# 64-byte starts for the on-chip buffers, and the output bias moved from TensorE to VectorE, in a fused attention and expert-layer kernel

## The chip, the cores and the metric

One core of a Trainium2 chip runs the whole kernel as one program. The metric is the device time in microseconds, lower is better. Matmuls run on TensorE (PE; PEld is its weight load), element-wise work on VectorE (DVE), ScalarE (ACT) and GpSimd (POOL), and DMA is issued from the queues of SyncE (SP), ACT and POOL.

## What is computed

The input x has 2048 rows of 512 values. After a layer norm, the rows go through attention (16 query heads, 4 key/value heads, head size 128, causal) and, side by side, through an expert layer (32 experts, 6 per token, at most 192 tokens per expert). The two results are multiplied.

```python
def reference(x, ...):
    xn = layernorm(x)
    q, k, v = xn @ Wq + bq, xn @ Wk + bk, xn @ Wv + bv      # then rope on q and k
    s = softmax(mask(q @ k.T / sqrt(16))) @ v               # per head
    s = s @ Wo + bo                                          # 2048 to 512 columns
    logits = xn @ gate_w.T                                   # top 6 of 32 experts
    routed = sum over the 6 of weight * down(silu(gate(xn)) * up(xn))
    shared = sd(clip(silu(sg(xn)) * su(xn)))
    return x + s * silu(routed + shared)
```

## The kernel before

All matmuls work on float32 values that are split in two float32r parts, a high and a low one. `three_passes` (lines 75 to 79) is one product: high by high (L77), high by low (L78), low by high (L79). In the names that the profile shows for a matmul, the moving operand stands first and the stationary one second: `wo_hi,left` streams `wo_hi` past weights that were loaded from `left`.

The program has these stages, one after the other, with some overlap at their seams:

- `project`: layer norm, transposes (L554), gate logits, value rows (`values`, 16 tiles, each with one bias matmul L581), routing, then 20 heads of q and k (`head`, twelve matmuls for each of four column groups) and the shared expert. The stationary operands of the heads are `w_hi`/`w_lo`, the moving ones `xt_hi`/`xt_lo`.
- `attend`: for each key/value head, four query heads. Scores (L1041 to L1043, stationary `left`/`bands`, moving `right`/`bands`), exponentials on ACT, transposes of the probabilities (L1064), and their product with the values (L77 to L79, stationary `bands`, moving `pt_hi`/`pt_lo`). Groups of three split matmuls and groups of up to four transposes take turns on PE.
- `experts`: 32 experts. Each has 16 pairs of gate/up matmuls (L1353, L1355), eight transposes of gathered tokens (L1131) and twelve down matmuls (L77 to L79, stationary `in_hi`/`in_lo`, moving `bands`). 1 MB and 0.5 MB of weights are loaded for each.
- `combine`: 16 tiles of 128 tokens. For each, PE multiplies the 16 heads' outputs with Wo: one bias matmul (L1555: 2 rows of ones by two rows that hold the high and low part of bo), then 48 split matmuls into one of four PSUM banks.

In `combine` a tile t goes like this. ACT rounds the heads of tile t+2 as soon as PE is done with tile t (`round_heads`, L1408, waits for `s_done`). DVE then makes their low part (`rest_of_heads`, L1497), blends the six expert rows of tile t (`blend`, six times L1506), hands the slots of tile t+2 to POOL (`next_slots`, L1513 and L1514), and ends the tile (`finish`, L1520 and L1523): it multiplies the PSUM bank with the gate that ACT has made (L1483), adds x, and SP stores the result. POOL answers the slots with a small operation (`tick`, L1093) and six gathers (L1475). PE starts tile t when `rest_of_heads` of t is done and the bank is free (L1553 to L1555).

The sequence on each engine is the order of the program text; nothing is reordered by a planner.

Where the buffers begin follows from the order and sizes of their declarations: each begins at the next multiple of 32 bytes in every partition. In this kernel `one_r` begins at byte 20000, which is 32 past a multiple of 64, and so do all that follow up to `right`, whose size is 8200 bytes: `bo_parts`, `pair_raw`, `rows_raw`, `xn`, `t2`, `swapped_and_raw`, and later in the same place `bands`, `left`, `right`. What follows begins at multiples of 64: `xt_hi`, `xt_lo`, `wv_hi`, `wv_lo`, `w_hi`, `w_lo`, `inter_hi` in the first stage, `prob`, `pt_hi`, `pt_lo` in attention, `et`, `in_hi`, `in_lo`, `dn_raw`, `wo_hi`, `wo_lo` and `result` later. The slices that matmuls take out of a buffer begin at multiples of 64 from its start.

The row of bo is made in `project`: two copies are loaded on ACT's queue (L274), and POOL splits them in five steps after the transposes (L239 to L241).

Of the kernel before, what the change touches and what calls it, by code (L numbers as in the profile page):

```python
# [19 lines left out]
F32 = mybir.dt.float32  # L20
F32R = mybir.dt.float32r
# [3 lines left out]
ALU = mybir.AluOpType  # L25
AX = mybir.AxisListType

P = 128
T, C = 2048, 512
HEADS, KV, HD = 16, 4, 128  # L30
# [3 lines left out]
NT, NC = T // P, C // P  # L34
# [47 lines left out]
def project(nc, ins, d, keep, block):  # L82

    with ExitStack() as ctx:
        sb = lambda n, s, dt=F32: ctx.enter_context(nc.sbuf_tensor(n, s, dt))
        sem = keep["semaphore"]
# [9 lines left out]
        bv, bv_parts = sb("bv_rows", [2, C]), sb("bv_parts", [2, C], F32R)  # L96
        one_r = keep["one_r"]
        bo, bo_parts = sb("bo_rows", [2, C]), keep["bo_parts"]
        top_row = sb("top_row", [2, C])
# [34 lines left out]
        x_half_loaded, gw_loaded, bias_chain = sem("x_half_loaded"), sem("gw_loaded"), sem("bias_chain")  # L134
        gw_ready, one_ready = sem("gw_ready"), sem("one_ready")
        const_loaded, small_loaded, wv_loaded, rope_loaded, tok_loaded = (
            sem(n) for n in ("const_loaded", "small_loaded", "wv_loaded", "rope_loaded", "tok_loaded"))
        var_ready, sd_ready, xn_ready, xn_stored = (sem(n) for n in ("var_ready", "sd_ready", "xn_ready", "xn_stored"))
        chain, parts_ready = sem("chain"), sem("parts_ready")
# [76 lines left out]
        def _(pool):  # L216
            pool.memset(zero_u[:, :], 0).then_inc(zero_ready, 1)

            pool.wait_ge(const_loaded, 16)
            pool.wait_ge(small_loaded, 48)  # L220
            first, second, unit = (cst[0:2, C_ID + k:C_ID + k + 1].to_broadcast([2, C]) for k in (0, 1, C_ONES - C_ID))
# [16 lines left out]
            bias_rows(bv, top_row, bv_parts)  # L238
            pool.wait_ge(xt_ready, NT)  # L239
            pool.wait_ge(parts_ready, 1)  # L240
            bias_rows(bo, top_row, bo_parts)  # L241
            pool.wait_ge(tok_loaded, 16)
# [28 lines left out]
        def _(act):  # L271
            act.dma_start(gw[:, :, :], ins["gate_w"]).then_inc(gw_loaded, 16)
            act.dma_start(bv[:, :], ins["bv"].rearrange("a c -> (a c)").partition_broadcast(2)).then_inc(small_loaded, 16)
            act.dma_start(bo[:, :], ins["bo"].rearrange("a c -> (a c)").partition_broadcast(2)).then_inc(small_loaded, 16)  # L274
            act.dma_start(ebias[:, :], ins["ebias"].partition_broadcast(P)).then_inc(small_loaded, 16)
# [73 lines left out]
            for g in range(NG):  # L349
                if g + 1 < NG:  # L350
                    silu(g + 1)
                for r in range(4):
                    t = 4 * g + r
# [7 lines left out]
        def _(dve):  # L361
# [95 lines left out]
            score = ra  # L457
            dve.wait_ge(small_loaded, 48)
            link(v.tensor_tensor(rb, score, ebias[:, :].unsqueeze(1).to_broadcast([P, NT, E]), ALU.add))
# [87 lines left out]
        def _(pe):  # L547
# [99 lines left out]
    return {"turned": rot_ready, "row_stored": row_stored, "scattered": scattered, "xn_stored": xn_stored, "wv_ready": wv_ready,  # L647
            "shared_ready": shared_ready, "down_psum": down_psum, "down_evicted": down_evicted}


def attention_parts(nc, keep):

    with ExitStack() as ctx:
        sb = lambda n, s, dt=F32: ctx.enter_context(nc.sbuf_tensor(n, s, dt))
        m = {"prob": sb("prob", [P, HU * TG])}
        m |= {n: sb(n, [P, PRING, TG], F32R) for n in ("pt_hi", "pt_lo")}
        m |= {n: sb(n, [P, 2, TG]) for n in ("inv_cols", "head_out")}
        m |= {"mask": sb("mask", [P, TG]), "chunk_min": sb("chunk_min", [P, NRING, 4]), "row_min": sb("row_min", [P, NRING]),
              "chunk_sum": sb("chunk_sum", [P, NG, 4, NG])}
        m |= {n: sb(n, [P, NG, 4]) for n in ("row_sum", "inv_sum")}  # L660
    return m
# [434 lines left out]
def expert_parts(nc, keep):  # L1096
# [10 lines left out]
    with ExitStack() as ctx:  # L1107
        sb = lambda n, s, dt=F32: ctx.enter_context(nc.sbuf_tensor(n, s, dt))
        m |= {"dn_raw": sb("dn_raw", [P, 2, NI, C]), "et": sb("et", [P, 2, NC, 2, CAP], F32R), "sums": sb("sums", [P, 2, 2, NI * CAP]),
              "low": sb("low", [P, 2, NI, CAP])}  # L1110
        m |= {n: sb(n, [P, 2, NI * CAP]) for n in ("silu", "inner")}
        m |= {n: sb(n, [P, 2, NI, CAP], F32R) for n in ("in_hi", "in_lo")}
        m |= {"rows_out": sb("rows_out", [HALF, 2, 2, C]), "wo_raw": sb("wo_raw", [P, 1, C])}
        m |= {n: sb(n, [P, HEADS, C], F32R) for n in ("wo_hi", "wo_lo")}
# [273 lines left out]
def mix_parts(nc, keep):  # L1388
# [8 lines left out]
    with ExitStack() as ctx:  # L1397
        sb = lambda n, s, dt=F32: ctx.enter_context(nc.sbuf_tensor(n, s, dt))
        m["chosen"] = sb("chosen", [P, 2, K, C])
        m |= {n: sb(n, [P, 2, C]) for n in ("mixed", "gate", "result")}  # L1400
# [12 lines left out]

def combine(nc, ins, d, keep, out, block, mlp, m):

# [76 lines left out]
    def _(dve):  # L1492
# [23 lines left out]
        def finish(t, b, bank):  # L1516
            dve.wait_ge(s_done, t + 1 + CR)
            dve.wait_ge(written[b], 8 * (t - b) + 16)
            dve.wait_ge(gate_ready, t + 1)
            v.tensor_tensor(result[:, b, :], p_s[:, bank, :], gate[:, b, :], ALU.mult).then_inc(end_chain, 1)  # L1520
            dve.wait_ge(x_loaded[b], 8 * (t - b) + 16)
            dve.wait_ge(end_chain, t + 1)
            v.tensor_tensor(result[:, b, :], result[:, b, :], x[:, b, :], ALU.add).then_inc(result_ready, 1)  # L1523

        def step(t, q, ahead):
            if ahead:
                rest_of_heads(t + 2, q % 2)
            blend(t, q % 2)
            if ahead:
                next_slots(t + 2, q % 2)  # L1530
            finish(t, q % 2, q)
        dve.sem_inc(o_ready, CR)
        dve.sem_inc(result_ready, BANKS)
# [14 lines left out]
    @block.tensor  # L1548
    def _(pe):
        with pe.Fori(0, NT // BANKS) as i:  # L1550
            for q in range(BANKS):
                t, b = BANKS * i + q, q % 2
                pe.wait_ge(o_ready, t + 1 + CR)  # L1553
                pe.wait_ge(result_ready, t + 1)
                nc.tensor.matmul(p_s[:, q, :], keep["one_r"][:, :], keep["bo_parts"][:, :], start=True, stop=False)  # L1555
                for h in range(HEADS):
                    last = three_passes(nc, p_s[:, q, :], o_hi[b][:, h, :], o_lo[b][:, h, :],
                                        wo_hi[:, h, :], wo_lo[:, h, :], False, h == HEADS - 1)
                last.then_inc(s_done, 1)


def build(nc, ins, out):
# [10 lines left out]
    with ExitStack() as ctx:  # L1573
        sb = lambda n, s, dt=F32: ctx.enter_context(nc.sbuf_tensor(n, s, dt))
        keep = {"cst": sb("cst", [P, C_END]), "slot": sb("slot", [P, K, NT], U32), "weight": sb("weight", [P, K, NT]),
                "slot_now": sb("slot_now", [P, 2, K], U32), "weight_now": sb("weight_now", [P, 2, K]), "tick": sb("tick", [1, 1]),
                "index": sb("index", [HALF, 2 * E], U32)}
        keep |= {n: sb(n, [2, w], F32R) for n, w in (("one_r", P), ("bo_parts", C))}
        keep |= {"pair_raw": sb("pair_raw", [P, 2, NG * TG]), "rows_raw": sb("rows_raw", [P, NT * HD]),
# [8 lines left out]
        experts(nc, ins, d, keep, block, early, attention, mlp, mix)  # L1588
        combine(nc, ins, d, keep, out, block, mlp, mix)

# [52 lines left out]
```

## Time and profile before

| | |
|---|---|
| time, median of 3 runs | 1920.8 us (1920.01 to 1923.45) |
| the profiled execution | 1923.72 us, span 1921.8 us |
| mean granted TensorE clock | 0.996 |
| PE busy | 1853.5 us (96% of the span) |
| DVE / ACT / POOL busy | 1462.7 / 1135.9 / 711.0 us |
| DMA | 230.17 MB |

The span is the time from the first to the last instruction; the rest of the execution's time lies around it. Matmuls are pipelined and their ends are modelled, so the time that a matmul costs is read from the distance of its start to the next one's start, not from its duration alone.

### The profile page before, as it was taken

The numbers are of one execution on the slowest core, as the hardware profiler recorded it, in microseconds if no ns is written. First come the engines' busy times: TensorE is split into PE (matmuls) and PEld (weight loads), VectorE is DVE, ScalarE is ACT, GpSimd is POOL, SyncE is SP. The second block draws the span as 40 slices with busy tenths as digits, with TensorE's granted clock in tenths as the row PEclk, the third lists the DMA queues.
The fourth block names the chain that finished last, engine by engine and source line by source line (L and its number), as shares of the span: only waits on it lengthen the run. The fifth ranks groups of instructions, "written<-read, shape, count | busy, mean of one in ns | idle before, by whom it ended". The sixth has DMA issues, their size and how long they took to land.

```text
span 1921.8 us, 31238 instructions
## 1 busy us (share of the span) xinstructions
PE 1853.5 (96%) x10050; PEld 1543.8 (80%) x10050; DVE 1462.7 (76%) x2777; ACT 1135.9 (59%) x2413; POOL 711.0 (37%) x541
## 2 busy tenths in 40 slices
PE   6999999999999999999999999999999999999998
PEld 3678888778888878888888888788878888887776
DVE  7787787378888788888788887888876676666776
ACT  2345554266776676766676766666765777761221
POOL 1157721432110521212421105212116777547775
PEclk9999999999999999999999999999999999999999
DMA  6243333411221111211212211111315999987742
GB/s 238 94 129 118 121 119 107 140 63 43 74 69 46 50 56 45 86 53 39 61 39 78 67 47 53 52 49 34 94 56 171 310 307 304 311 275 267 277 166 81
DMA packets 139112, 230.17 MB, mean 120 GB/s; under 512 B 29937, under 2 KB 71025, under 8 KB 132472
## 3 DMA queue, kind: packets, MB, share of 16 engines
q1 hardware_dynamic: 61280, 137.22, 21.3%
q10 hardware_dynamic: 62872, 66.31, 10.9%
q0 software_dynamic: 14848, 25.26, 4.3%
q8 instruction: 58, 0.95, 0.2%
q14 instruction: 54, 0.44, 0.1%
HBM read 173.97 MB, written 67.31 MB: 126 GB/s over the span
## 4 chain that ended last, share of the span: by engine, by line
PE 83%; DVE 7%; DMA 5%; ACT 2%; issue 2%; POOL 0%; ACTq 0%; DVEq 0%; POOLq 0%; SPq 0%
PE banks L77 17%; PE banks L79 16%; PE banks L78 16%; PE banks L1064 11%; PE banks L1041 6%; PE banks L1043 6%; PE banks L1042 6%; PE banks L1353 4%; DVE head_out L1017 3%; DMA dn_raw<-in_wdn 2%; DMA inv_cols<-inverse_sums 2%; PE banks L1355 2%; PE banks L1131 1%; DMA rows_raw<-xn_rows,index 1%; DVE chunk_min L975 0%
## 5 line engine op out<-in xcount | busy, mean ns | idle before, releaser
L918 ACT ACTIVATE pt_hi<-banks 128x512 fp32r<-128x512 f32 (+3 forms) x640 | 342.4, 535 | 281.3 <-PE banks L1064 276.6
L999 DVE TENSOR_TENSOR pt_lo<-banks,pt_hi 128x512 fp32r<-128x512 f32 (+3 forms) x640 | 389.7, 609 | 107.3 <-ACT pt_hi L918 100.2
L904 ACT ACTIVATE prob<-banks,row_min 128x512 f32<-128x512 f32 (+3 forms) x640 | 397.2, 621 | 45.8 <-DVE row_min L992 33.7
L1064 PE MATMUL banks<-cst,prob 128*128 128x128 f32 x2176 | 342.8, 273 | 0.6 <-DVE pt_lo L999 0.6
L1064 PEld LDWEIGHTS banks<-cst,prob 128*128 128x128 f32 x2176 | 270.5, 141 | 59.4 <-DVE pt_lo L999 4.2
L811 POOL TENSOR_TENSOR left<-pair_raw,cst 128x512 fp32r<-128x512 f32 x64 | 83.3, 1302 | 616.4 <-PE banks L1043 606.1
L77 PE MATMUL banks<-pt_hi,bands 128*128 128x512 f32 (+3 forms) x640 | 284.7, 445 | 21.0 <-DVE head_out L1017 20.4
L975 DVE TENSOR_REDUCE chunk_min<-banks 128x1 f32<-128x512 f32 (+1 forms) x384 | 251.6, 655 | 44.8 <-PE banks L1043 29.0
L1041 PE MATMUL banks<-right,left 128*128 128x512 f32 (+3 forms) x640 | 238.3, 372 | 7.7 <-ACT prob L904 7.2
L79 PE MATMUL banks<-pt_hi,bands 128*128 128x512 f32 (+3 forms) x640 | 233.6, 365 | 0.0
L78 PE MATMUL banks<-pt_lo,bands 128*128 128x512 f32 (+3 forms) x640 | 233.6, 365 | 0.0
L1043 PE MATMUL banks<-right,bands 128*128 128x512 f32 (+3 forms) x640 | 232.5, 363 | 0.0
L1042 PE MATMUL banks<-bands,left 128*128 128x512 f32 (+3 forms) x640 | 230.9, 361 | 0.0
L77 PEld LDWEIGHTS banks<-pt_hi,bands 128*128 128x128 f32 x640 | 121.4, 190 | 38.7 <-DVE head_out L1017 35.2
L1041 PEld LDWEIGHTS banks<-right,left 128*128 128x128 f32 x640 | 120.4, 188 | 35.7 <-ACT prob L904 15.7
L1475 POOL DMA_INDIRECT chosen<-expert_rows,slot_now x96 | 128.3, 1336 | 31.6 <-issue 30.9
L79 PEld LDWEIGHTS banks<-pt_hi,bands 128*128 128x128 f32 x640 | 120.5, 188 | 19.3
L1042 PEld LDWEIGHTS banks<-bands,left 128*128 128x128 f32 x640 | 120.6, 188 | 18.4
L1043 PEld LDWEIGHTS banks<-right,bands 128*128 128x128 f32 x640 | 120.4, 188 | 18.1
L247 POOL DMA_INDIRECT slot_token<-tok,scat x96 | 103.9, 1082 | 80.7 <-DVE scat L493 51.7
L1355 PE MATMUL banks<-et,bands 128*128 128x192 f32 x512 | 129.1, 252 | 0.0
L904 ACT ACTIVATION_READ_ACCUMULATOR prob<-banks,row_min 128x1 f32 x640 | 128.9, 201 | 0.0
(220 smaller groups left out, 3826.0 us busy)
## 6 DMA issues: line engine op xcount, KB each, us to landing
pair_raw<-in_wgu SPq DMA_DIRECT2D x32, 1024.0 KB, 8.1
qk_heads<-t SPq DMA_DIRECT2D x80, 256.0 KB, 2.5
pair_raw<-qk_heads SPq DMA_DIRECT2D x80, 256.0 KB, 3.4
inv_cols<-inverse_sums ACTq DMA_DIRECT2D x64, 256.0 KB, 3.1
o_heads<-head_out ACTq DMA_DIRECT2D x64, 256.0 KB, 2.4
pair_raw<-o_heads SPq DMA_DIRECT2D x16, 1024.0 KB, 4.9
dn_raw<-in_wdn ACTq DMA_DIRECT2D x30, 512.0 KB, 6.8
expert_rows<-rows_out ACTq DMA_DIRECT2D x32, 384.0 KB, 4.4
```

Of the source, the lines that this page charges most:

```text
L77: nc.tensor.matmul(out, a_hi, b_hi, start=first, stop=False)
L78: nc.tensor.matmul(out, a_hi, b_lo, start=False, stop=False)
L79: return nc.tensor.matmul(out, a_lo, b_hi, start=False, stop=last)
L904: nc.scalar.activation(prob[:, at:at + w], p_s[:, m % SRING, 0:w], ACT.Exp, bias=row_min[:, row % NRING:row % NRING + 1], scale=-1.0, accu ...
L918: nc.scalar.activation(pt_hi[:, m % PRING, x:TG], p_t[:, m % TRING, x:TG], ACT.Copy)\
L975: v.tensor_reduce(part, s, AX.X, ALU.min).then_inc(min_chain, 1)
L999: v.tensor_tensor(pt_lo[:, m % PRING, x:TG], p_t[:, m % TRING, x:TG], pt_hi[:, m % PRING, x:TG].bitcast(F32), ALU.subtract).then_inc(pt_re ...
L1041: nc.tensor.matmul(out, q_hi[:, a], k_hi[:, keys], start=True, stop=False)
L1042: nc.tensor.matmul(out, q_hi[:, a], k_lo[:, keys], start=False, stop=False)
L1043: nc.tensor.matmul(out, q_lo[:, a], k_hi[:, keys], start=False, stop=True).then_inc(scores_ready, 1)
L1064: last = nc.tensor.transpose(p_t[:, m % TRING, i * P:(i + 1) * P], prob[:, at:at + P], ident)
L1355: last = nc.tensor.matmul(bank[:, 0:CAP], gu_lo[b][:, c, w], et[:, b, c, 0, :], start=False, stop=c == NC - 1)
```

## The change

Every buffer is declared with a start at a multiple of 64 bytes. The row of bo is loaded to all 128 partitions (`bias_row`, 128x512) and stays there; VectorE adds it in `finish` ahead of the multiplication, so the multiplication now reads SBUF where it read PSUM. The bias matmul L1555 is gone, and the first head's first matmul opens the PSUM group. POOL no longer splits the two rows of bo. `one_r` moves into the first stage, where the value rows still use it.

```diff
-        sb = lambda n, s, dt=F32: ctx.enter_context(nc.sbuf_tensor(n, s, dt))
+        sb = lambda n, s, dt=F32: ctx.enter_context(nc.sbuf_tensor(n, s, dt, align_bytes=64))
...
-        one_r = keep["one_r"]
-        bo, bo_parts = sb("bo_rows", [2, C]), keep["bo_parts"]
+        one_r = sb("one_r", [2, P], F32R)
...
-            pool.wait_ge(small_loaded, 48)
+            pool.wait_ge(small_loaded, 32)
...
             bias_rows(bv, top_row, bv_parts)
-            pool.wait_ge(xt_ready, NT)
-            pool.wait_ge(parts_ready, 1)
-            bias_rows(bo, top_row, bo_parts)
...
-            act.dma_start(bo[:, :], ins["bo"].rearrange("a c -> (a c)").partition_broadcast(2)).then_inc(small_loaded, 16)
+            act.dma_start(keep["bias_row"][:, :], ins["bo"].rearrange("a c -> (a c)").partition_broadcast(P)).then_inc(bias_loaded, 16)
...
-            dve.wait_ge(small_loaded, 48)
+            dve.wait_ge(small_loaded, 32)
...
             dve.wait_ge(written[b], 8 * (t - b) + 16)
+            v.tensor_tensor(result[:, b, :], p_s[:, bank, :], keep["bias_row"][:, :], ALU.add).then_inc(end_chain, 1)
             dve.wait_ge(gate_ready, t + 1)
-            v.tensor_tensor(result[:, b, :], p_s[:, bank, :], gate[:, b, :], ALU.mult).then_inc(end_chain, 1)
+            dve.wait_ge(end_chain, 2 * t + 1)
+            v.tensor_tensor(result[:, b, :], result[:, b, :], gate[:, b, :], ALU.mult).then_inc(end_chain, 1)
             dve.wait_ge(x_loaded[b], 8 * (t - b) + 16)
-            dve.wait_ge(end_chain, t + 1)
+            dve.wait_ge(end_chain, 2 * t + 2)
             v.tensor_tensor(result[:, b, :], result[:, b, :], x[:, b, :], ALU.add).then_inc(result_ready, 1)
...
+        dve.wait_ge(early["bias_loaded"], 16)
         dve.sem_inc(o_ready, CR)
...
-                nc.tensor.matmul(p_s[:, q, :], keep["one_r"][:, :], keep["bo_parts"][:, :], start=True, stop=False)
                 for h in range(HEADS):
                     last = three_passes(nc, p_s[:, q, :], o_hi[b][:, h, :], o_lo[b][:, h, :],
-                                        wo_hi[:, h, :], wo_lo[:, h, :], False, h == HEADS - 1)
+                                        wo_hi[:, h, :], wo_lo[:, h, :], h == 0, h == HEADS - 1)
...
-        keep |= {n: sb(n, [2, w], F32R) for n, w in (("one_r", P), ("bo_parts", C))}
+        keep["bias_row"] = sb("bias_row", [P, C])
```

The first line pair stands at five places, for all buffers of all stages. With it `bands`, `left`, `right`, `pair_raw`, `rows_raw` and `xn` begin at multiples of 64, and the others still do.

## Rows read from the trace of the kernel before

**Rows 1.** The page: the span, and the chain that ended last, by engine.
```profile
span 1921.8 us, 31238 instructions
...
PE 83%; DVE 7%; DMA 5%; ACT 2%; issue 2%; POOL 0%; ACTq 0%; DVEq 0%; POOLq 0%; SPq 0%
```
**Rows 2.** Busy time in stretches: attention, then the experts (stretch, length, engines).
```profile
440.00:1465.00 1025.00, 997.90 (x5816) 846.50 (x5815) 822.31 (x1770) 705.45 (x1832) 234.25 (x175) 1.00 0.20 58
1465.00:1725.00 260.00, 254.02 (x1629) 226.31 (x1628) 179.12 (x222) 190.21 (x206) 173.81 (x106) 0.99 0.88 296
```
**Rows 3.** Groups by shape, PE, 120 to 365 us (heads): busy us, mean ns.
```profile
L78 PE MATMUL banks<-xt_lo,w_hi 128*128 128x512 f32 x297 | 115.5, 389 | 0.0
```
**Rows 4.** Timeline of PE in the heads, first and last of 52 (start, us).
```profile
200.05 0.39 PE L77 MATMUL banks<-xt_hi,w_hi 128*128 128x512 f32 x1
...
211.61 0.39 PE L77 MATMUL banks<-xt_hi,w_hi 128*128 128x512 f32 x1
```
**Rows 5.** Timeline of PE in the last stage: one tile, its middle left out.
```profile
1796.88 0.39 PE L79 MATMUL banks<-wo_hi,bands 128*128 128x512 f32 x1
1797.20 0.50 PE L1555 MATMUL banks<-bo_parts,one_r 2*128 2x512 f32 x1
1797.63 0.50 PE L77 MATMUL banks<-wo_hi,left 128*128 128x512 f32 x1
...
1798.20 0.39 PE L79 MATMUL banks<-wo_hi,bands 128*128 128x512 f32 x1
...
1807.30 0.40 PE L79 MATMUL banks<-wo_hi,bands 128*128 128x512 f32 x1
...
1809.01 0.50 PE L1555 MATMUL banks<-bo_parts,one_r 2*128 2x512 f32 x1
```
**Rows 6.** Groups by shape, whole span: 512 columns wide in attention.
```profile
L78 PE MATMUL banks<-pt_lo,bands 128*128 128x512 f32 x448 | 176.5, 394 | 0.0
...
L1043 PE MATMUL banks<-right,bands 128*128 128x512 f32 x400 | 158.5, 396 | 0.0
```
**Rows 7.** Groups by shape, whole span: two of the experts' groups.
```profile
L1355 PE MATMUL banks<-et,bands 128*128 128x192 f32 x512 | 129.1, 252 | 0.0
...
L78 PE MATMUL banks<-bands,in_hi 128*96 128x512 f32 x128 | 50.4, 394 | 0.0
```
**Rows 8.** Chain of waits at the end (start, us, what).
```profile
1891.81 1.93 ACT right L1408
...
1916.92 0.64 ACT gate L1483
```
**Rows 9.** Timeline of DVE, one tile of the last stage: its first and last operation.
```profile
1811.07 2.29 DVE L1497 TENSOR_TENSOR bands<-pair_raw,left 128x2048 fp32r<-128x2048 f32 x1 [2.74 <-ACT left L1408]
...
1819.39 0.69 DVE L1523 TENSOR_TENSOR result<-result,rows_raw 128x512 f32<-128x512 f32 x1
```
**Rows 10.** Timeline of POOL in the last stage.
```profile
1764.79 0.18 POOL L1093 TENSOR_TENSOR tick<-cst 1x1 f32<-1x1 f32 x1
...
1793.74 1.28 POOL L1475 DMA_INDIRECT chosen<-expert_rows,slot_now  x1 [0.31 <-issue]
...
1811.56 2.67 POOL L1475 DMA_INDIRECT chosen<-expert_rows,slot_now  x1 [0.30 <-issue]
...
1818.60 0.18 POOL L1093 TENSOR_TENSOR tick<-cst 1x1 f32<-1x1 f32 x1 [1.34 <-DVE slot_now L1514]
1819.33 1.04 POOL L1475 DMA_INDIRECT chosen<-expert_rows,slot_now  x1 [0.55 <-issue]
```
**Rows 11.** Timeline of POOL in the first stage.
```profile
10.16 1.21 POOL L227 TENSOR_TENSOR bv_parts<-bv_rows,cst 2x512 fp32r<-2x512 f32 x1 [9.26 <-DMA ebias<-in_ebias]
...
111.20 1.56 POOL L247 DMA_INDIRECT slot_token<-tok,scat  x1 [51.74 <-DVE scat L493]
```
**Rows 12.** DMA issues: the nearest load of one row to 128 partitions.
```profile
inv_cols<-inverse_sums ACTq DMA_DIRECT2D x64, 256.0 KB, 3.1
```
**Rows 13.** Groups by line, DVE, last stage: the multiplication of the finish.
```profile
L1520 DVE TENSOR_TENSOR result<-banks,gate 128x512 f32<-128x512 f32 x16 | 11.1, 692 | 5.4 <-ACT gate L1483 5.4
```

More of the change, by code:

```diff
@@ L134, in project @@
         x_half_loaded, gw_loaded, bias_chain = sem("x_half_loaded"), sem("gw_loaded"), sem("bias_chain")
-        gw_ready, one_ready = sem("gw_ready"), sem("one_ready")
+        gw_ready, one_ready, bias_loaded = sem("gw_ready"), sem("one_ready"), sem("bias_loaded")
         const_loaded, small_loaded, wv_loaded, rope_loaded, tok_loaded = (
@@ L647, in project @@
     return {"turned": rot_ready, "row_stored": row_stored, "scattered": scattered, "xn_stored": xn_stored, "wv_ready": wv_ready,
-            "shared_ready": shared_ready, "down_psum": down_psum, "down_evicted": down_evicted}
+            "shared_ready": shared_ready, "down_psum": down_psum, "down_evicted": down_evicted, "bias_loaded": bias_loaded}
 def attention_parts(nc, keep):
     with ExitStack() as ctx:
-        sb = lambda n, s, dt=F32: ctx.enter_context(nc.sbuf_tensor(n, s, dt))
+        sb = lambda n, s, dt=F32: ctx.enter_context(nc.sbuf_tensor(n, s, dt, align_bytes=64))
         m = {"prob": sb("prob", [P, HU * TG])}
@@ L1107, in expert_parts @@
     with ExitStack() as ctx:
-        sb = lambda n, s, dt=F32: ctx.enter_context(nc.sbuf_tensor(n, s, dt))
+        sb = lambda n, s, dt=F32: ctx.enter_context(nc.sbuf_tensor(n, s, dt, align_bytes=64))
         m |= {"dn_raw": sb("dn_raw", [P, 2, NI, C]), "et": sb("et", [P, 2, NC, 2, CAP], F32R), "sums": sb("sums", [P, 2, 2, NI * CAP]),
@@ L1397, in mix_parts @@
     with ExitStack() as ctx:
-        sb = lambda n, s, dt=F32: ctx.enter_context(nc.sbuf_tensor(n, s, dt))
+        sb = lambda n, s, dt=F32: ctx.enter_context(nc.sbuf_tensor(n, s, dt, align_bytes=64))
         m["chosen"] = sb("chosen", [P, 2, K, C])
@@ L1411, in mix_parts, with combine @@
     return m
-def combine(nc, ins, d, keep, out, block, mlp, m):
+def combine(nc, ins, d, keep, out, block, early, mlp, m):
     o_raw, shared, x, o_hi, o_lo, chosen, mixed, gate, result = (
@@ L1573, in build @@
     with ExitStack() as ctx:
-        sb = lambda n, s, dt=F32: ctx.enter_context(nc.sbuf_tensor(n, s, dt))
+        sb = lambda n, s, dt=F32: ctx.enter_context(nc.sbuf_tensor(n, s, dt, align_bytes=64))
         keep = {"cst": sb("cst", [P, C_END]), "slot": sb("slot", [P, K, NT], U32), "weight": sb("weight", [P, K, NT]),
@@ L1588, in build @@
         experts(nc, ins, d, keep, block, early, attention, mlp, mix)
-        combine(nc, ins, d, keep, out, block, mlp, mix)
+        combine(nc, ins, d, keep, out, block, early, mlp, mix)
 def lay_out(L0_attn_x, L0_attn_Wq, L0_attn_bq, L0_attn_Wk, L0_attn_bk, L0_attn_Wv, L0_attn_bv, L0_attn_Wo,
```

## The prediction, written before the change was run

> **What bounds the kernel now.** I read the page first, then the stretches, then the starts of single matmuls on TensorE (PE). The chain that ended last runs through PE for 83% of the span [rows 1], and in the two longest stages PE is busy for 997.9 of 1025.0 us (97%) and for 254.0 of 260.0 us [rows 2]. The reader is to see that hardly anything else can be won here: time goes down if a matmul costs less, or if there are fewer. A matmul's cost is the distance of its start to the next start. In the heads, 52 matmuls in a row, over four accumulation groups of twelve, start 11.56 us apart from first to last, so 226.7 ns each [rows 4]. In the last stage the same shape goes slower: from 1798.20 to 1807.30 there are 39 steps, 233.3 ns each [rows 5]. The clock is not the reason: both stand at the upper level, 2.4 GHz, and the whole run has a mean granted clock of 0.996. What differs is where the operands begin. In the heads both begin at multiples of 64 bytes; in the last stage the stationary one comes from `left`, `right` or `bands`, 32 bytes past. The modelled durations sort the same way over the whole kernel: 389 ns in the heads [rows 3], 394 ns for three of attention's groups, where the stationary operand or both are 32 past, and 396 ns for the fourth [rows 6], 394 ns in the experts' down product, where only the moving one is [rows 7].
>
> The end of the program does not hang on PE's last tile. The chain's last piece of PE is the end of tile 13; from there it is ACT (1891.81), VectorE's low part and blend of tile 13, slots, POOL's gathers for tile 15, blend of tile 15, and the gate at 1916.92 [rows 8]. So what a tile saves counts 14 times, and the 25.1 us behind it stay.
>
> **The change, part by part.** *The bias matmul goes.* A tile takes 11.81 us, from one L1555 to the next [rows 5]. The bias matmul costs more than one slot: from the L79 ahead of it, at 1796.88, to the first L79 behind it, at 1798.20, 1.32 us pass, where three steps of 233.3 ns make 0.70: 0.62 us [rows 5]. Without it a tile is 48 steps of 233.3 ns, 11.20 us, if the step from tile to tile costs no more than the step from group to group in the heads, which shows none [rows 4]. That is 0.61 us a tile, 8.5 us for 14. The lower bound is one slot, 0.23 us a tile.
>
> *Aligned operands in the last stage.* At the heads' cadence a tile is 48 times 226.7 ns, 10.88 us: 0.32 us more, 4.5 us for 14. Bounds: nothing, and these 4.5 us. Together the last stage gives 13.0 us.
>
> *Aligned operands in attention.* There the matmuls come in threes between transposes, and no row shows an aligned three in such a place. The lower bound of the gain is nothing; the upper is the last stage's 6.7 ns for all 3,840 matmuls of scores and values, 25.7 us. Between them I take the durations, which are the nearest rows: behind a break I allow the aligned ones 390 instead of 389 ns (a guess of mine), so 4 ns for 448 of L78, 448 of L79 and 400 of L1042, and 6 ns for 400 of L1043 [rows 6]: 3.6 + 1.6 + 2.4 = 7.6 us. L77 and L1041 carry the switch from and to the transposes in their durations; I give them nothing. At a PE share of 97% [rows 2] this is 7.4 us.
>
> *Aligned operands in the experts.* The twelve down matmuls of an expert have 5 ns to win each, 60 ns [rows 3, 7]. The 32 gate/up matmuls have no aligned counterpart of their widths (252 ns for the narrow ones, rows 7); between nothing and 6.7 ns each I take half, 107 ns, as load and stream are both in play there. For 31 experts this makes 5.2 us. DMA is busy for 0.88 of that stage [rows 2], and a faster PE asks for the weights earlier; I take 4.5 us, with bounds 0 and 9.1 (31 times 44 times 6.7 ns).
>
> Heads, shared expert and transposes keep their cadence: the first two have aligned operands already.
>
> *VectorE's addition.* It is a 128x512 operation from PSUM and SBUF like L1520, 0.69 us [rows 13]. From the low part's start at 1811.07 to the end of L1523 at 1820.08 VectorE's tile takes 9.01 us, and ahead of it it waits 2.74 us for ACT, which waits for PE [rows 9]. L1520 today waits for the gate, 5.4 us in 16 tiles or 0.34 each [rows 13], which the addition now fills, so a tile becomes about 9.4 us. A shorter tile of PE takes 0.93 us out of the wait for ACT as well: 2.74 - 0.4 - 0.93 leaves 1.4 us. Behind the addition stand the multiplication, the add of x, the store, and the next tile's low part, which PE needs only one whole tile later. Without that cover it would cost 0.4 us a tile, 6 us. In the last tile the addition runs beside the gate, which takes 0.64 us [rows 8]: cost about 0.05 us.
>
> *POOL's gathers* are late next. Its cycle is 11.81 less 1.34 us of waiting, 10.47 us, and three cycles without a wait, from the tick at 1764.79 to the end of the last gather at 1795.02, took 10.08 us each [rows 10]. PE's 10.88 us leaves 0.4 us. The multiplication now has two inputs in SBUF, as L1497 and L1523 have: the gather that starts beside L1497 took 2.67 us, the one that spans L1523 took 1.04 [rows 9, 10]. I take the second, of the same size as the multiplication: nothing. The Trainium skill (SBUF — State Buffer, "Who interferes with whom") says that a VectorE instruction with two SBUF inputs and a GpSimd instruction that reads SBUF block each other for a whole instruction. By that the multiplication could hold each cycle for up to its own length; the long gather agrees, the one over L1523 does not show it.
>
> *Start of the kernel.* The row is loaded to 128 partitions, 256 KB like the load that lands in 3.1 us today [rows 12], ahead of the small load that POOL waits for until 9.26 us [rows 11]. Bounds: nothing, or its bytes at the experts' 296 GB/s [rows 2] with everything behind it late, 0.9 us. I take +0.3. POOL's five splitting steps lie in a wait that ends 51.74 us long for routing [rows 11]: their end gives nothing. The wait of VectorE for the row at the last stage's start is over since the first.
>
> Sum: -13.0 - 7.4 - 4.5 + 0.3 = -24.6 us against the profiled execution's 1923.7, 1899.1. That execution is 2.9 us above the median of the runs shown, so the forecast is 1896 us.
>
> **Rivals.** *Alignment changes nothing on PE.* Then the last stage gives 8.5, the rest nothing: 1920.8 - 8.5 + 0.3 = 1912.6 us. For it: attention's threes are mostly breaks, and no buffer is seen in both places. Against it: the two cadences, each steady over ten microseconds, and durations that sort by start over all stages. The Trainium skill (SBUF — State Buffer, "Specifications (TRN2)") gives SBUF 16-byte cachelines with a penalty for each crossing into a new one. Since 32 is a multiple of 16, a shift by 32 crosses no more of them, and by it the time would be that 1912.6 us; the 226.7 and 233.3 ns do not agree with it.
>
> *The tile step, not the bias matmul, costs the 0.6 us*, and alignment gives nothing: two waits and a loop end stand at the same place. Then 14 slots of 0.23 go, 3.3 us: 1917.8, no change that shows. Against it: the heads pass their waits without a gap [rows 4].
>
> *POOL becomes the bound of the last stage.* If the multiplication lengthens one gather a tile as L1497 does, by 2.67 - 1.04 = 1.63 us, the cycle is 12.1 us, 0.3 over today's tile; over 13 tiles the stage loses 3.8 instead of winning 13.0: 1913. *If the addition does so too* the cycle is 13.7 us and the stage loses 25, against the 11.6 won elsewhere: 1934, slower than before. It decides from a cycle of 12.7 us on. Against both: the gather over L1523 at 1.04 us.
>
> **How the numbers follow.** Forecast 0.58; alignment without effect 0.20; the tile step 0.08; POOL once 0.07, twice 0.05; 0.02 for what I don't see. A change within 0.2% (3.8 us) can't be told from none. Faster: 0.58 + 0.20 + 0.07 = 0.85; same 0.09; slower 0.06. The forecast's own range is 1884 (most of attention's upper bound) to 1906 (none of it, and half of the experts'). With the second rival's 1912.6 and POOL's 1913 the range is 1884 to 1914.
>
> **What would show it.** L1555 gone and 10.9 us from tile to tile on PE, 226.7 ns per step, says that both halves of the last stage were right; 11.2 says bias alone. Durations of 389 to 391 ns in attention's L78, L79, L1042 and L1043 confirm the alignment term, and the stretch from the first scores to the experts should be 7 us shorter. An expert should take about 0.15 us less. The wait of L1497 for ACT near 1.4 us and gathers of at most 10.5 us a tile show that VectorE and POOL are still covered. It is wrong if attention's short runs of three hide the load anyway, or hide nothing at all.

## The result, and the profile after

The changed kernel takes 1913.03 us (median of 6 runs, 1911.05 to 1916.94) against 1922.43 for the kernel before in the same session: a ratio of 0.9955, 95% interval 0.994 to 0.997, so 9.4 us less. The forecast was 24.6 us less. The profiled execution is the fastest of the six, so its stages add up to more: 1909.2 against 1921.8 us, 12.6 us. The stages below run from the first matmul of one to the first of the next; the attention is counted from the first transpose of its probabilities, and the seam from the last gate/up matmul. "Again" is a second profile of the kernel before.

| stage, us | before | again | after | forecast of the change |
|---|---|---|---|---|
| start, to the first head matmul | 104.0 | 104.6 | 102.0 | +0.3 |
| heads, shared expert, turning | 301.8 | 301.6 | 301.5 | 0 |
| attention | 1055.6 | 1054.6 | 1055.9 | -7.4 |
| experts | 256.9 | 255.6 | 255.7 | -4.5 |
| seam to the last stage | 8.0 | 9.3 | 9.5 | 0 |
| 14 tiles of the last stage | 165.4 | 165.7 | 153.8 | -13.0 |
| two tiles and the end | 30.1 | 30.1 | 30.7 | 0 |

The gain is in the last stage, about 2 us come at the start, and nothing came in the attention. The page, with the share of the chain by engine, answers to [rows 1]:

```profile
span 1909.2 us, 31231 instructions
...
PE 76%; DVE 6%; issue 5%; POOL 5%; DMA 4%; ACT 2%; ACTq 0%; POOLq 0%; DVEq 0%; SPq 0%
```

POOL has risen from 0 to 5% of the chain. Attention and experts in stretches (the answer to [rows 2]): PE is as busy as before.

```profile
438.00:1464.00 1026.00, 999.49 (x5823) 847.38 (x5822) 822.06 (x1769) 704.40 (x1832) 235.56 (x175) 1.00 0.20 58
1464.00:1720.00 256.00, 250.31 (x1614) 223.44 (x1612) 178.24 (x222) 188.74 (x205) 182.22 (x106) 0.99 0.89 299
```

Timeline of PE over one tile of the last stage, as [rows 5]: the first matmul of a tile, and of the next.

```profile
1801.32 0.39 PE L79 MATMUL banks<-wo_hi,bands 128*128 128x512 f32 x1
1801.55 0.40 PE L77 MATMUL banks<-wo_hi,right 128*128 128x512 f32 x1
1801.79 0.39 PE L78 MATMUL banks<-wo_lo,right 128*128 128x512 f32 x1
1802.01 0.39 PE L79 MATMUL banks<-wo_hi,bands 128*128 128x512 f32 x1
...
1812.54 0.40 PE L77 MATMUL banks<-wo_hi,left 128*128 128x512 f32 x1
```

L1555 is gone, and the step over the tile's edge (1801.32 to 1801.55) is like any other. A tile takes 10.99 us, 48 steps of 229.0 ns, not 226.7; the steps of a three are 231, 226 and 229 ns. Groups by shape over the whole span, as [rows 6] (busy us, mean ns):

```profile
L78 PE MATMUL banks<-pt_lo,bands 128*128 128x512 f32 x448 | 177.1, 395 | 0.0
L1039 PE MATMUL banks<-right,bands 128*128 128x512 f32 x400 | 158.7, 397 | 0.0
...
L79 PE MATMUL banks<-wo_hi,bands 128*128 128x512 f32 x256 | 100.4, 392 | 0.0
```

The attention's 394 and 396 ns are now 395 and 397, although all these operands begin at multiples of 64 bytes. VectorE in the last stage, as [rows 9]; the lines of this stage stand four or two earlier than before (L1493 was L1497, L1518 was L1520, L1521 was L1523, L1471 and L1089 were L1475 and L1093):

```profile
1811.13 0.69 DVE L1515 TENSOR_TENSOR result<-banks,bias_row 128x512 f32<-128x512 f32 x1
1811.85 0.69 DVE L1518 TENSOR_TENSOR result<-result,gate 128x512 f32<-128x512 f32 x1
1812.58 0.69 DVE L1521 TENSOR_TENSOR result<-result,rows_raw 128x512 f32<-128x512 f32 x1
1814.69 2.29 DVE L1493 TENSOR_TENSOR bands<-pair_raw,right 128x2048 fp32r<-128x2048 f32 x1 [1.42 <-ACT right L1404]
```

The addition takes 0.69 us, and the low part still waits 1.42 us for ACT: VectorE is covered as worked out. POOL, as [rows 10], is not:

```profile
1801.80 0.53 POOL L1089 TENSOR_TENSOR tick<-cst 1x1 f32<-1x1 f32 x1
...
1811.77 1.00 POOL L1471 DMA_INDIRECT chosen<-expert_rows,slot_now  x1 [0.30 <-issue]
1812.80 0.52 POOL L1089 TENSOR_TENSOR tick<-cst 1x1 f32<-1x1 f32 x1
1813.46 1.03 POOL L1471 DMA_INDIRECT chosen<-expert_rows,slot_now  x1
1814.81 3.05 POOL L1471 DMA_INDIRECT chosen<-expert_rows,slot_now  x1 [0.31 <-issue]
```

Before, from the middle of the stage on, a tick waited 1.34 us for its slots [rows 10]. Now it comes after the last gather at once and lasts 0.52 us: it starts at 1812.80 and ends at 1813.32, about where L1521, an addition of two SBUF tensors, ends. The gather beside L1493 takes 3.05 us, not 2.67: it starts 0.12 us behind the start of L1493, where the other started 0.49 us behind that of L1497, and both end 0.87 to 0.88 us behind its end. The gather at 1811.77 starts 0.08 us ahead of the multiplication L1518 and takes 1.00 us. That is the rule that the forecast weighed and did not take, in the Trainium skill (SBUF — State Buffer, "Who interferes with whom"): a VectorE instruction with two SBUF inputs and a GpSimd instruction that reads SBUF hold each other up. The trace after agrees. The gather on which the forecast took the multiplication as free (1819.33, 1.04 us) started 0.06 us ahead of L1523; another in the trace before starts inside it, here from VectorE and from POOL:

```profile
1774.42 0.71 DVE L1523 TENSOR_TENSOR result<-result,rows_raw 128x512 f32<-128x512 f32 x1
1774.74 1.31 POOL L1475 DMA_INDIRECT chosen<-expert_rows,slot_now  x1
```

The chain at the end:

```profile
1897.62 2.12 DMA chosen<-expert_rows,slot_now
...
1904.54 0.64 ACT gate L1479
1905.21 0.70 DVE result L1518
...
1906.01 0.69 DVE result L1521
```

The last gather's start was at 1909.24 of 1921.8 us before, and is at 1897.62 of 1909.2 now. But PE's last matmul starts 9.0 us ahead of the end (1900.20), where it was 6.8 (1915.01): the end, behind POOL's last gathers, comes 2.1 us later against PE.

### The profile page after: what moved, and what is told of

It is laid out like the page before. It is cut to its first block, busy times and chain, and to the rows that moved or that the text cites. A ratio compares the mean times of both kernels' runs of the same rounds, so it can differ in the third digit from the quotient of the medians.

```text
span 1909.2 us, 31231 instructions
## 1 busy us (share of the span) xinstructions
PE 1840.3 (96%) x10033; PEld 1543.1 (81%) x10034; DVE 1473.3 (77%) x2793; ACT 1134.9 (59%) x2413; POOL 722.4 (38%) x536
## 4 chain that ended last, share of the span: by engine, by line
PE 76%; DVE 6%; issue 5%; POOL 5%; DMA 4%; ACT 2%; ACTq 0%; POOLq 0%; DVEq 0%; SPq 0%
PE banks L77 14%; PE banks L78 13%; PE banks L79 13%; PE banks L1060 11%; PE banks L1037 6%; PE banks L1039 6%; PE banks L1038 6%; POOL chosen L1471 4%; PE banks L1349 4%; DVE head_out L1013 3%; DMA dn_raw<-in_wdn 2%; PE banks L1351 2%; DMA inv_cols<-inverse_sums 1%; PE banks L1127 1%; DVE chunk_min L971 1%
## 5 line engine op out<-in xcount | busy, mean ns | idle before, releaser
L78 PE MATMUL banks<-pt_lo,bands 128*128 128x512 f32 (+3 forms) x640 | 234.2, 366 | 0.0
L79 PE MATMUL banks<-pt_hi,bands 128*128 128x512 f32 (+3 forms) x640 | 233.8, 365 | 0.0
L243 POOL DMA_INDIRECT slot_token<-tok,scat x96 | 101.5, 1057 | 120.5 <-DVE scat L489 91.6
L1471 POOL DMA_INDIRECT chosen<-expert_rows,slot_now x96 | 132.6, 1382 | 26.8 <-issue 25.0
L79 PEld LDWEIGHTS banks<-pt_hi,bands 128*128 128x128 f32 x640 | 120.5, 188 | 19.9
```

The costliest lines, as they stand in the source:

```text
L78: nc.tensor.matmul(out, a_hi, b_lo, start=False, stop=False)
L79: return nc.tensor.matmul(out, a_lo, b_hi, start=False, stop=last)
L1471: pool.indirect_dma_start(chosen[:, b, k, :], None, d["expert"], bass.IndirectOffsetOnAxis(ap=slot[:, b, k:k + 1], axis=0), bounds_check=E ...
```

## The experiments

"Distance" below is the place of `wo` (and with it `et`, `prob`, `pt`, all behind `right`) less that of `left`, `right` and `bands`, in bytes within 256. Before the change it is 32, after it 64; it comes of the 8 bytes by which `right` is wider than 2,048 columns, rounded up to the alignment. In the heads both operands are at the same place. The granted clock between 1740 and 1870 us is 1.00 in every kernel below, so no step in this stage is longer by the clock.

**Bias move alone.** The changed kernel without the alignment, in all five places:

```
-        sb = lambda n, s, dt=F32: ctx.enter_context(nc.sbuf_tensor(n, s, dt, align_bytes=64))
+        sb = lambda n, s, dt=F32: ctx.enter_context(nc.sbuf_tensor(n, s, dt))
```

> The changed kernel with the old starts (multiples of 32): left, right and bands are again 32 bytes past a multiple of 64, wo_hi and wo_lo are not; the bias is added by VectorE. Theory S (the starts of the two operands set TensorE's cadence in long rows of matmuls): 233.3 ns per step in the last stage, 11.20 us per tile, and a time some 2.8 us (14 tiles by 0.20 us) over that of the changed kernel, so about 6 us under the kernel before. Theory B (the bias matmul itself leaves the following 48 steps slower, the starts do nothing): 229 ns and 10.99 us per tile, and the changed kernel's time, 9 us under the kernel before.

1911.04 us, ratio 0.9950 (0.9937 to 0.9964): as much as the whole change. From tile to tile on PE:

```profile
1797.80 0.39 PE L77 MATMUL banks<-wo_hi,right 128*128 128x512 f32 x1
1809.00 0.39 PE L77 MATMUL banks<-wo_hi,left 128*128 128x512 f32 x1
1820.20 0.39 PE L77 MATMUL banks<-wo_hi,right 128*128 128x512 f32 x1
```

11.20 us, 48 steps of 233.3 ns: the bias matmul cost the 0.61 us that the forecast read for it, 14 times 0.61 = 8.5 us. The end comes 7.2 us behind the start of PE's last matmul. POOL's ticks take 0.18 us here, and it is a gather that the multiplication holds up (POOL, then VectorE):

```profile
1807.74 0.18 POOL L1089 TENSOR_TENSOR tick<-cst 1x1 f32<-1x1 f32 x1
1808.21 1.49 POOL L1471 DMA_INDIRECT chosen<-expert_rows,slot_now  x1 [0.28 <-issue]
1808.10 0.69 DVE L1518 TENSOR_TENSOR result<-result,gate 128x512 f32<-128x512 f32 x1
```

**Alignment alone.** The kernel before, with `align_bytes=64` in the same five places.

> The kernel before with all starts at multiples of 64 and nothing else changed; bias matmul as before. Theory S: after the transient behind each bias matmul the steps are 229 ns instead of 233.3, a tile takes 11.6 instead of 11.81 us, and the time falls by 14 times 0.2, some 3 us; attention's groups of three stay as they were. Theory B: 233.3 ns, 11.81 us and the kernel before's time within 1 us. The forecast's own view, that attention gains too, would be 10 to 12 us less.

1918.82 us, ratio 0.9991 (0.9979 to 1.0002): not to be told from nothing. The steps fall to 229.3 ns and the tile to 11.64 us. The attention takes 1055.7 us, against 1055.6.

**Alignment to 128.** The changed kernel with `align_bytes=128`.

> The changed kernel with starts at multiples of 128: both operands of the last stage, of attention and of the experts then begin at the same remainder of 128 and of 64. Theory S in the form that a difference of the two starts within 128 bytes costs (0 in the heads: 226.7 ns, 64 in the changed kernel: 229.0 ns, 32 in the kernel before: 233.3 ns): 226.7 ns per step, 10.88 us per tile, 1.5 us less than the changed kernel. Theory S in the form that a multiple of 64 is all that counts, and theory B: 229 ns and 10.99 us per tile, no difference to the changed kernel.

1907.23 us, ratio 0.9932 (0.9917 to 0.9947). But on PE in the last stage it is worse than the changed kernel, 232.4 ns and 11.15 us (its profile has the attention at 1053.0 us):

```profile
L79 PE MATMUL banks<-wo_hi,bands 128*128 128x512 f32 x256 | 101.0, 395 | 0.0
```

Better aligned and slower: with this the forecast's reason fell. Of what is left, the place of one operand against the other was next; here the distance is 128.

**POOL later at the start.** One line in the changed kernel, so that POOL's splitting of the value bias stays clear of VectorE's normalization:

```
             pool.wait_ge(small_loaded, 32)
+            pool.wait_ge(xn_ready, 4)
```

> The changed kernel, with POOL's splitting of the value bias held back until VectorE has normalized the first four tiles (one more wait). Theory P (GpSimd's five small operations slow VectorE's normalization, 4.32 us for four in the kernel before, 3.60 us in the changed one, 1.91 us where POOL is idle): the four take 1.9 us, the heads begin 1 to 1.7 us earlier than in the changed kernel and the time falls by as much. Rival: the normalization waits for data, not for POOL, and takes 3.6 us again; then nothing is gained, and the value bias is late by up to 4 us, which its first use at 24 us hides.

1911.31 us, ratio 0.9954 (0.9941 to 0.9967). The four normalizations take 1.92 us instead of 3.60, and yet the first value matmul starts at 19.88 us instead of 18.98; the heads begin at 101.5 instead of 102.0. Nothing is won there: the value matmuls wait for `wv_lo`.

**Distance 0.** The changed kernel with another width:

```
-"right": sb("right", [P, T + 2], F32R)
+"right": sb("right", [P, T + 128], F32R)
```

> The changed kernel with the buffer right 128 columns wider than T instead of 2. All buffers still begin at multiples of 64 bytes, but wo, et, prob and pt, which lie behind right, now stand at the same place within 512 bytes as left, right and bands (64 bytes in), where in the changed kernel they stand 64 bytes further on. Computes the same. Measured so far in the last stage, distance between the two operands of a matmul within 512 bytes and mean step: 32 bytes 233.3 ns (before, bias alone), 64 bytes 229.0 ns (changed kernel), 128 bytes 232.4 ns (alignment 128); the heads, at distance 0, 226.7 ns in every kernel. Theory distance: the place of one operand relative to the other sets the step, and 0 is the best: the last stage at 226.7 ns, 10.88 us a tile, 14 x 0.11 = 1.5 us off the changed kernel, unless GpSimd, which has no gap left at 10.99 us, holds it at that. Theory own place: each operand's own multiple of 64 sets it: 229 ns, 10.99 us, as the changed kernel. In the attention the distance theory expects the pt and bands matmuls back at the durations of the heads, 389 ns instead of 394, and up to 7 us less there; the other expects 1056 us as before.

1908.07 us, ratio 0.9923 (0.9895 to 0.995). 226.8 ns a step, 10.88 us a tile:

```profile
L1039 PE MATMUL banks<-right,bands 128*128 128x512 f32 x400 | 157.8, 394 | 0.0
...
L79 PE MATMUL banks<-wo_hi,bands 128*128 128x512 f32 x256 | 99.6, 389 | 0.0
```

The last stage is at the heads' 389 ns. The attention is not (394), and takes 1056.5 us.

**Distance 0 without alignment.** The bias move alone, with the same width; every one of these operands begins 32 bytes past a multiple of 64.

> The bias move alone, without the alignment, with right 128 columns wider than T: left, right, bands and wo, et, prob, pt now all stand 32 bytes into a multiple of 64, and at distance 0 from one another. Computes the same. Theory distance: 226.7 ns a step and 10.88 us a tile in the last stage although nothing there is aligned to 64 bytes. Theory own place: 233.3 ns and 11.20 us as with the bias move alone. If a start at 32 bytes were itself dear, more than 233.3 ns.

1912.9 us, ratio 0.9946 (0.9929 to 0.9962), its experts at 260.8 us, of which 6.3 us are a wait for `et`. In the last stage:

```profile
L79 PE MATMUL banks<-wo_hi,bands 128*128 128x512 f32 x256 | 99.6, 389 | 0.0
```

10.88 us a tile. With not one operand aligned the steps are as short as in the heads; the multiple of 64 does nothing by itself.

**Distance 256.** The changed kernel with `right` at `T + 64`.

> The changed kernel with right 64 columns wider than T: wo, et, prob and pt 256 bytes from left, right and bands within 512 bytes, everything at 64 bytes into a multiple of 128 as in e5_distance_0. Computes the same. Theory distance within 512 bytes: like the 128 bytes, slower than 229 ns (some 232 to 234 ns, 11.15 to 11.2 us a tile). If only the place within 128 bytes counts: as e5_distance_0, 226.7 ns. Theory own place: 229 ns.

1910.38 us, ratio 0.9935 (0.9906 to 0.9964); 226.7 ns and 10.88 us. The 128 bytes of the alignment to 128 cost, 256 do not: the expectation by 512 bytes missed, and 256 is like 0.

**The kernel before, again.**

> The kernel before, unchanged, profiled a second time, to see how much a stage's length differs between two profiled executions: the single profiles so far put the start at 104.0 us before and at 100.5 to 102.0 in the five changed kernels, the attention at 1055.6 before and 1052.8 to 1056.7. If the start and the attention come out within 0.5 us of the first profile (104.0, 1055.6), differences of 2 to 3 us between kernels are the kernels'; if they move by 2 us or more, they are the execution's. The last stage is expected at 11.81 us a tile either way.

1923.33 us. The second column of the table: 0.6 us more at the start, 1.0 less in the attention, 1.3 less in the experts, 1.3 more in the seam. Differences of this size between single profiles say nothing. Over all thirteen changed or repeated kernels the attention stands between 1052.8 and 1059.8 us, the experts between 253.7 and 262.6. How much of that wider spread belongs to the kernels is open, as none but the kernel before was profiled twice; the six executions of the changed kernel alone lie 5.9 us apart.

**No addition.** The changed kernel at distance 0, without L1515:

```
-            v.tensor_tensor(result[:, b, :], p_s[:, bank, :], keep["bias_row"][:, :], ALU.add).then_inc(end_chain, 1)
             dve.wait_ge(gate_ready, t + 1)
-            dve.wait_ge(end_chain, 2 * t + 1)
-            v.tensor_tensor(result[:, b, :], result[:, b, :], gate[:, b, :], ALU.mult).then_inc(end_chain, 1)
+            v.tensor_tensor(result[:, b, :], p_s[:, bank, :], gate[:, b, :], ALU.mult).then_inc(end_chain, 1)
```

> The changed kernel at distance 0 (right 128 columns wider, as e5_distance_0) with VectorE's addition of the bias row left out: the gate multiplies straight out of PSUM, as before the change. The output lacks the bias. It prices the addition. Theory: TensorE alone sets the tiles (10.88 us stay), and the addition costs only at the end, where GpSimd comes late since VectorE's products now read SBUF twice: from the start of tile 15 to the end of the span, less two tiles, 9.0 us in e5_distance_0 (8.7 in the changed kernel, 6.5 before) fall to about 7, the ticks last 0.18 us instead of 0.52, and GpSimd waits for slots again; the whole is some 2 us faster. Rival: the end does not change by more than 0.5 us, and the late end came of the shorter tile alone (GpSimd's own work of 10.5 to 10.9 us a tile).

The output lacks the bias. 1911.07 us, ratio 0.9915 (0.9882 to 0.9947), not to be told from the kernel with the addition. POOL:

```profile
1815.22 0.18 POOL L1089 TENSOR_TENSOR tick<-cst 1x1 f32<-1x1 f32 x1
...
1825.91 0.18 POOL L1089 TENSOR_TENSOR tick<-cst 1x1 f32<-1x1 f32 x1 [1.34 <-DVE slot_now L1510]
```

The ticks are back at 0.18 us, and in some tiles POOL waits for slots again. The ticks fall beside the multiplication now (1815.04 and 1825.97 us), which reads PSUM here, and no longer beside the addition of x; the second SBUF input of the multiplication is not what held them up, as they take 0.18 us in the bias move alone as well. But the end falls only from 9.2 to 8.6 us behind PE's last matmul's start, and from 9.0 to 8.4 us by the tile count of the expectation: of the late end the addition is 0.6 us. The rest goes with the shorter tile, which runs into POOL's own pace. With the addition in place the end is 7.2 us behind at 11.20 us a tile (bias move alone, distance 192), 7.3 at 11.15 (alignment to 128), 9.0 at 10.99 and 9.2 at 10.88. The expected 2 us missed.

**Before, at distance 0.** The kernel before with `right` at `T + 128`.

> The kernel before, bias matmul and all, with nothing changed but right 128 columns wider than T instead of 2, so that wo, et, prob and pt stand at distance 0 from left, right and bands within 256 bytes (all 32 bytes into a multiple of 64). Computes the same. Theory distance: the last stage's steps fall from 233.2 to 226.7 ns, 47 x 6.5 ns = 0.31 us a tile, 11.50 us (the longer steps after the bias matmul, 240 ns, may give another 0.05), 14 tiles 4.3 us; no change in the attention (1055 us) or the experts. Rival: the bias matmul's own disturbance stays and the tile falls less than 0.2 us, as in the alignment alone (11.64).

1922.97 us, ratio 0.9985 (0.997 to 1.0). The tile takes 11.53 us, 11.81 - 11.53 = 0.28 less, 3.9 us over 14, about as expected; the attention (1055.6 us) does not move.

**Distance 192.** The changed kernel with `right` at `T + 48`.

> The changed kernel with right 48 columns wider than T: distance 192 bytes. Computes the same. Measured in the last stage: 0 and 256 bytes 226.7 ns, 32 bytes 233.3, 64 bytes 229.0, 128 bytes 232.4. If the rule is periodic in 256 bytes and the same in both directions, 192 is 64 the other way: 229 ns and 10.99 us a tile. If not, it lies between 227 and 234 ns and only the value is learnt.

233.3 ns, 11.20 us a tile (1913.97 us, one run). It is not like 64: if places counted alike in both directions, 192 would be 64 the other way.

**`right` alone apart.** 128 bytes of space ahead of `right`, with the early stages' layout moved alike:

```
+        sb("early_gap", [P, 32])
-        swapped_and_raw = sb("swapped_and_raw", [P, T + 2])
+        swapped_and_raw = sb("swapped_and_raw", [P, T + 96])
...
-"right": sb("right", [P, T + 2], F32R)
+"gap": sb("gap", [P, 32]), "right": sb("right", [P, T + 96], F32R)
```

> The changed kernel with 128 bytes of unused space ahead of right (and the same in the early stages' layout), and right 96 columns wider than T: left, bands, wo, et, prob and pt at distance 0 from one another, right alone 128 bytes off. Computes the same. A control inside one run: tiles with odd number take their high heads from right, those with even number from left. Theory distance: even tiles at 226.7 ns, 10.88 us, odd tiles slower, two matmuls of three at some 232 to 235 ns: 11.0 to 11.15 us. In the attention the rule, if it acts there, lengthens the steps behind the matmuls of right with left and right with bands (242.3 and 231.6 ns at distance 0) by some 5 ns, 375 of each by 10 ns or 3.5 us, and leaves that of bands with left (230 ns); if the attention's steps are set by something else, none of the three moves by more than 1.5 ns. That is the cause that the forecast gave for its 7.4 us.

1919.08 us, one run, with the longest experts of all (262.6 us). Two successive tiles on PE, then groups by shape (attention, last stage):

```profile
1798.18 0.39 PE L77 MATMUL banks<-wo_hi,left 128*128 128x512 f32 x1
1809.07 0.40 PE L77 MATMUL banks<-wo_hi,right 128*128 128x512 f32 x1
1820.28 0.39 PE L77 MATMUL banks<-wo_hi,left 128*128 128x512 f32 x1
```

```profile
L1040 PE MATMUL banks<-right,bands 128*128 128x512 f32 x400 | 158.0, 395 | 0.0
...
L77 PE MATMUL banks<-wo_hi,right 128*128 128x512 f32 x128 | 50.4, 394 | 0.0
L77 PE MATMUL banks<-wo_hi,left 128*128 128x512 f32 x128 | 50.0, 390 | 0.0
```

In one run, tiles from `left` take 10.89 us and tiles from `right` 11.21, a little more than expected. With two matmuls of three at 232.4 ns and one at 226.7, these would take 11.06. All their steps are long, 233.0, 233.0 and 234.5 ns on average, also the one behind L79, whose operands `wo_hi` and `bands` stand at distance 0 from one another. So a matmul's step does not go by the distance of its own two operands alone. In the attention the steps behind `right` with `left`, `right` with `bands` and `bands` with `left` are 241.4, 233.4 and 230.5 ns, where distance 0 gave 242.3, 231.6 and 230.0: one up by 1.8, one down by 0.9, and that of `bands` with `left` up by 0.5. The stage as a whole is no longer or shorter than before by more than its scatter (1054.7 us).

## Why the prediction was wrong, step by step

- **Bias matmul, 8.5 us: right.** The bias move alone makes a tile 11.20 us long, as worked out.
- **Aligned operands in the last stage, 4.5 us: 2.9 us** (11.20 to 10.99, 14 times). The step that failed is "what differs is where the operands begin", read as multiples of 64 bytes. It is where they begin relative to each other. The heads' 226.7 ns belong to distance 0, which the alignment did not bring; it moved 32 to 64. At distance 0 or 256 the whole term is there on PE (10.88 us), at distance 0 with operands aligned or not. And of the 2.9 us only 1.6 reached the end: the 14 tiles and the end take 186.1 us in the bias move alone and 184.5 in the changed kernel.
- **Attention, 7.4 us: none** (+0.3 us, and the second profile of before is 1.0 lower than the first). This is the step that made the forecast wrong: the nearest rows by duration, 389 against 394 to 396 ns, were taken for one cause. The operands of the scores, `left`, `right` and `bands`, stood at distance 0 from one another in both kernels and lasted 394 to 396 ns and more, and `pt`, the operand of the values, was moved to 64, 0 and 256 without a change beyond 3 ns. Why these matmuls last 394 ns and more was not found; alignment or distance as the cause of the 5 ns and more over the heads is ruled out for the layouts tried. The lower bound of the term, nothing, was the true one.
- **Experts, 4.5 us: 1.2 us between the two profiles**, less than the 1.3 us by which the kernel before differs from itself. Here too the term was built on durations: the down matmul L78, forecast to fall from 394 to 389 ns, took 400 (397 in the second profile of before).
- **VectorE: right.** The addition took 0.69 us and the wait for ACT 1.42, forecast 1.4.
- **POOL: the cover of 0.4 us was not there.** The multiplication was costed at nothing by one gather over L1523, which started 0.06 us ahead of it; the one in the same trace that started inside L1523 took 1.31 us, and in the bias move alone one that starts inside the multiplication takes 1.49. In the trace after it is the tick beside L1521 (0.34 us) and the gather beside L1493 (0.38 us) that are longer. POOL has no wait for slots left, its cycle is PE's 10.99 us, and the end comes 2.1 us later against PE than before. "The 25.1 us behind it stay" was off by little: the two tiles and the end take 30.7 us instead of 30.1, as the shorter tiles save 1.6 us and the late gathers take 2.1.
- **Start, +0.3 us: -2.0 us.** The first value matmul starts at 18.98 instead of 20.04 us. The rest arises later and is not settled; the kernels tried begin the heads between 100.5 and 103.5 us, and before at 104.0 and 104.6. The alignment alone begins them at 101.3, so the bias load alone can't be the cause.
- **The rivals.** The measured time stands where the first put it (1912.6), but that is luck in part: alignment does change PE, by 2.9 us in the last stage, of which 1.6 reached the end, and a change of 1.6 us is less than the spread of single executions. The tile step as the cost is refuted by the bias move alone. POOL as the bound came in part: no tile became longer, only the end. By the 16-byte cachelines of the Trainium skill (SBUF — State Buffer, "Specifications (TRN2)") a start at 32 bytes costs nothing by itself; distance 0 without alignment, at 226.8 ns, agrees.

By parts: bias matmul 8.5 us, distance 2.9, the last two tiles 1.6, less POOL's 2.1, is 10.9 us in the last stage to the end; the interval of the measured 9.4 us, 5.8 to 11.5, holds it.

The best that the runs point to is the changed kernel with `right` at `T + 128`: 1908.07 us, 0.9923 of before. By the last stage it is 1.4 us better than the changed kernel (152.4 against 153.8); by their intervals the two totals can't be told apart.

## What to carry to other kernels

Where the same matmul shape steps at two speeds in two stages, compare the operands' places against each other, not only against a round number, and test with a change of one buffer's width. Do not carry a difference in modelled durations to a stage where no row shows the fast case; there the lower bound, nothing, is the better forecast. And before a matmul is traded for VectorE work that reads SBUF twice, look at how long GpSimd's own work for a tile is against the new, shorter tile, and read it from a row where GpSimd starts inside such an operation, not ahead of it.

## What the runs showed of the hardware

The step of a 512-column matmul in the last stage, with the distance of the moving from the stationary operand within 256 bytes and the kernels that show it:

| distance, bytes | step, ns | tile, us | shown by |
|---|---|---|---|
| 0 | 226.7 to 226.8 | 10.88 | distance 0 (aligned or not), distance 256 |
| 32 | 233.3 | 11.20 | bias move alone |
| 64 | 229.0 | 10.99 | the changed kernel |
| 128 | 232.4 | 11.15 | alignment to 128 |
| 192 | 233.3 | 11.20 | distance 192 |

It is neither monotone nor symmetric, and the runs do not say what in the chip makes it. Each distance other than 0 was seen for all three matmuls at one pair of places only (64 to 128, for instance), and the control with `right` alone apart shows steps that the own pair's distance does not give; that equal places are fast is shown, that the distance alone sets the rest is not. The Trainium skill (SBUF — State Buffer, "Who interferes with whom") lists two SBUF read ports for TensorE, one for the moving operand and one for the weight load, independent of each other. By that alone one would not expect the place of one against the other to matter; here it is worth up to 6.6 ns a matmul, and the measurement decides. In the control inside one run the tiles take 10.89 and 11.21 us in turns, and at distance 0 the same two kinds of tile take 10.88 us both.

POOL's gathers beside VectorE, over the last stage of all fourteen traces: a gather that starts 0.05 us or more behind the start of a two-SBUF operation (L1493, L1518 or L1521 of the changed kernel), while it runs, ends 0.86 to 0.93 us behind its end (282 gathers from 1740 us on), and one that starts up to 0.04 us behind or just ahead takes 1.0 to 1.1 us as elsewhere.
